# One GpSimd operation for the rests of two tiles, later projections, and a shorter root in a graph layer

**Profiler page.** How to read it: one execution, slowest core, us unless ns; L and a number is a source line. 1 busy time by engine, 2 the same in 40 slices (tenths; PEclk the granted TensorE clock), 3 DMA queues, 4 the chain that set the end, 5 groups by cost and what they waited for, 6 DMA issues and landing times.

```text
span 943.0 us, 10206 instructions
## 1 busy us (share of the span) xinstructions
PE 887.1 (94%) x3096; PEld 548.1 (58%) x3096; DVE 781.2 (83%) x1408; ACT 396.7 (42%) x694; POOL 730.6 (77%) x646
## 2 busy tenths in 40 slices
PE   7789999999999999999999999988999999998970
PEld 7645456666666656666666566645665655665640
DVE  4997976698889889888898889866888887988976
ACT  7841534344335443444335433334334443354432
POOL 7560699887988889888987888777887878889740
PEclk9999999999999999999999999998999999998995
DMA  9999999999999999999999999999999999999500
GB/s 204 231 316 305 315 304 307 322 331 337 326 323 325 353 332 330 318 350 338 325 336 318 346 328 324 299 307 294 314 322 321 342 324 313 330 325 322 161 23 22
DMA packets 283909, 282.02 MB, mean 299 GB/s; under 512 B 9936, under 2 KB 281936, under 8 KB 283856
## 3 DMA queue, kind: packets, MB, share of 16 engines
q1 hardware_dynamic: 147056, 140.99, 52.9%
q10 hardware_dynamic: 133920, 132.53, 47.7%
q0 software_dynamic: 2880, 7.87, 2.8%
HBM read 277.15 MB, written 4.19 MB: 298 GB/s over the span
## 4 chain that ended last, share of the span: by engine, by line
PE 78%; DVE 8%; ACT 5%; ACTq 4%; issue 3%; POOL 1%; DMA 0%; SPq 0%; DVEq 0%
PE psum L909 44%; PE psum L922 10%; PE psum L921 10%; PE psum L923 10%; ACTq L278 4%; DVE a_in L370 2%; PE psum L969 2%; ACT L L697 1%; POOL a_low L829 1%; PE psum L970 1%; ACT L L665 1%; ACT a_high L634 1%; ACT u_squared L669 1%; ACT y L657 1%; PE psum L957 0%
## 5 line engine op out<-in xcount | busy, mean ns | idle before, releaser
L829 POOL TENSOR_TENSOR a_low<-a_in,a_high 128x512 fp32r<-128x512 f32 x472 | 588.9, 1281 | 121.3 <-ACT a_high L634 121.0
L370 DVE STREAM_TRANSPOSE a_in<-a_in 128x2048 f32<-128x2048 f32 x256 | 575.0, 2288 | 90.2 <-DMA a_in<-adj 88.9
L909 PE MATMUL psum<-a_in,L 128*128 128x512 f32 x1104 | 520.1, 599 | 0.0
L634 ACT ACTIVATE a_high<-a_in 128x1024 fp32r<-128x1024 f32 x236 | 246.8, 1056 | 462.0 <-issue 194.8
L909 PEld LDWEIGHTS psum<-a_in,L 128*128 128x128 f32 x1104 | 209.3, 191 | 169.2 <-issue 149.6
L921 PE MATMUL psum<-a_high,L_high 128*128 128x512 f32 x472 | 280.2, 594 | 2.9 <-POOL a_low L829 2.8
L922 PE MATMUL psum<-a_low,L_high 128*128 128x512 f32 x472 | 187.9, 398 | 0.0
L923 PE MATMUL psum<-a_high,L_low 128*128 128x512 f32 x472 | 185.9, 394 | 0.0
L921 PEld LDWEIGHTS psum<-a_high,L_high 128*128 128x128 f32 x472 | 89.7, 190 | 74.0 <-issue 62.8
L922 PEld LDWEIGHTS psum<-a_low,L_high 128*128 128x128 f32 x472 | 89.4, 189 | 66.6 <-issue 55.6
L923 PEld LDWEIGHTS psum<-a_high,L_low 128*128 128x128 f32 x472 | 88.6, 188 | 21.0
(11 more groups left out here) (196 smaller groups left out, 523.8 us busy)
## 6 DMA issues: line engine op xcount, KB each, us to landing
a_in<-adj SPq DMA_DIRECT2D x260, 512.0 KB, 10.7
a_in<-adj ACTq DMA_DIRECT2D x252, 512.0 KB, 12.9
x_rows<-x POOLq DMA_DIRECT2D x32, 128.0 KB, 6.6
x_all<-x SPq DMA_DIRECT2D x28, 128.0 KB, 4.3
out<-y POOLq DMA_DIRECT2D x28, 128.0 KB, 5.7
x_all<-x SPq DMA_DIRECT2D x6, 64.0 KB, 2.4
out<-y SPq DMA_DIRECT2D x6, 64.0 KB, 1.8
x_all<-x ACTq DMA_DIRECT2D x2, 64.0 KB, 2.3
```

Of the source, the lines that this page charges most:

```text
L370: v.transpose(unit, unit).then_inc(unit_turned, 1)
L634: a.activation(a_high[:, h % HIGH_SLOTS, :, :].rearrange("p i (g r) -> p g i r", r=R), a_in[slot][:, :, columns_of(at)].rearrange("p g (i ...
L829: last = g_e.tensor_tensor(a_low[slot][:, :, columns], a_in[slot][:, :, columns], rounded.bitcast(F32), ALU.subtract)
L909: last = t_e.matmul(bank, L[:, UNIT_TILES * w + i, :], a_in[slot][:, :, at + R * i:at + R * (i + 1)], start=begins and i == (SPLIT_TILES i ...
```

**Timings so far.**

| what | before |
|---|---|
| median of 3 runs | 937.28 us (937.17 to 943.62) |
| the profiled execution: own time, span | 945.2 us, 943.0 us |
| PE busy | 887.1 us (94%) |
| DVE busy | 781.2 us (83%) |
| POOL busy | 730.6 us (77%) |
| ACT busy | 396.7 us (42%) |
| HBM read and written | 298 GB/s over the span |
| L829, POOL, one tile of rests, 472 times | 588.9 us, mean 1,281 ns |
| L370, DVE, one unit turned, 256 times | 575.0 us, mean 2,288 ns |
| idle of DVE before L370, most of it for the adj DMA | 90.2 us |

**Reference program.**

```python
def log_map_zero(y):
    n = _norm(y)
    return jnp.arctanh(jnp.clip(n, 0.0, MAX_TANH)) * y / n
def exp_map_zero(v):
    n = _norm(v)
    return jnp.tanh(n) * v / n
def h_mul(x, W):
    return exp_map_zero(log_map_zero(x) @ W)

h = h_add(h_mul(x, embed), embed_bias[None, :])
neigh = exp_map_zero(adj @ log_map_zero(h))          # 8192 x 8192 by 8192 x 128
out = h_mul(jnp.concatenate((x, neigh), axis=1), layer)
out = h_add(out, layer_bias[None, :])
return _layernorm(x + out, axis=-1)
```

**Modification.** GpSimd makes the rests of a unit's two tiles in one operation of 128 x 1024 in place of two of 128 x 512; the rounded parts keep their layout, tile after tile, and are read in the order of the unit. The projections come two units later, and some hooks of the chains move by one or two. The square root takes one cubic and one quadratic step in place of three quadratic ones. The rows of the last block are scaled by VectorE instead of ScalarE, and in the first stage ScalarE runs a one-column Ln or Tanh ahead of the next function that it will need.

```diff
-FIRST_EVEN, EVEN_PE, EVEN_ACT = 30, 17, 16
+FIRST_EVEN, EVEN_PE, EVEN_ACT = 30, 19, 16
-PAIR_PE = dict(project=1)
-PAIR_ACT = dict(lift=0, v_tanh=4, squares=9, log=14, tanh=19,
+PAIR_PE = dict(project=3)
+PAIR_ACT = dict(lift=0, v_tanh=6, squares=9, log=14, tanh=19,
...
-PAIR_DVE = dict(sums=6, y=11, log_argument=16, m_norm=21, coefs=26, residual=AHEAD + 1, variance=AHEAD + 2,
+PAIR_DVE = dict(sums=7, y=11, log_argument=16, m_norm=21, coefs=26, residual=AHEAD + 1, variance=AHEAD + 2,
...
-SHORT_ACT = dict(lift=0, v_tanh=4, squares=7, ...
-SHORT_DVE = dict(sums=6, y=9, ...
+SHORT_ACT = dict(lift=0, v_tanh=5, squares=7, ...
+SHORT_DVE = dict(sums=7, y=9, ...
-LAST_ACT = dict(v_tanh=20, squares=23, log=26, tanh=28)
-LAST_DVE = dict(sums=22, y=25, log_argument=28, m_norm=30, coefs=31, residual=31, variance=31, shift=31)
+LAST_ACT = dict(v_tanh=20, squares=23, log=25, tanh=27)
+LAST_DVE = dict(sums=22, y=25, log_argument=28, m_norm=29, coefs=30, residual=31, variance=31, shift=31)
...
-                v.tensor_scalar(half, clamped, -0.5, None, ALU.mult)
                 step(v.tensor_scalar(guess.bitcast(I32), clamped.bitcast(I32), -0.5, ROOT_GUESS, ALU.mult, ALU.add))
-                for i in range(3):
-                    step(v.tensor_tensor(t, half, guess, ALU.mult))
-                    step(v.tensor_tensor(t, t, guess, ALU.mult))
-                    made = guess if i < 2 or rsq is None else rsq
-                    last = v.scalar_tensor_tensor(out=made, in0=t, scalar=1.5, in1=guess, op0=ALU.add, op1=ALU.mult)
-                    if i < 2:
-                        step(last)
-                return last
+                v.tensor_scalar(half, clamped, -27.0 / 1024.0, None, ALU.mult)
+                step(v.tensor_tensor(t, clamped, guess, ALU.mult))
+                step(v.tensor_tensor(z, t, guess, ALU.mult))
+                step(v.scalar_tensor_tensor(out=t, in0=z, scalar=-10.0 / 3.0, in1=z, op0=ALU.add, op1=ALU.mult))
+                step(v.scalar_tensor_tensor(out=guess, in0=t, scalar=5.0, in1=guess, op0=ALU.add, op1=ALU.mult))
+                step(v.tensor_tensor(t, half, guess, ALU.mult))
+                step(v.tensor_tensor(t, t, guess, ALU.mult))
+                return v.scalar_tensor_tensor(out=guess if rsq is None else rsq, in0=t, scalar=0.5625, in1=guess,
+                                              op0=ALU.add, op1=ALU.mult)
...
+                    if c == PAIRS:
+                        dve.wait_ge(s["shift_made"], c + 1)
+                        for i, t in enumerate(tiles):
+                            last = v.tensor_scalar(y[:, t, :], y[:, t, :], N.scale[:, i:i + 1], N.shift[:, i:i + 1],
+                                                   ALU.mult, ALU.add)
+                        last.then_inc(out_made, 1)
...
+            def prepare(function):
+                n = next(prepared)
+                a.activation(unused[:, n:n + 1], ones[:, :], function)
...
-                run(((12, take_first_log), (13, take_first_tanh)), g)
+                run(((11, lambda: prepare(ACT.Ln)), (12, take_first_log), (12, lambda: prepare(ACT.Tanh)),
+                     (13, take_first_tanh), (13, lambda: prepare(ACT.Ln))), g)
...
             def low(u):
...
-                for i in range(SPLIT_TILES):
-                    columns = slice(at + R * i, at + R * (i + 1))
-                    rounded = a_high[:, h % HIGH_SLOTS, i, :].rearrange("p (g r) -> p g r", r=R)
-                    if i == 0:
-                        pool.wait_ge(high_made, h + 1)
-                    last = g_e.tensor_tensor(a_low[slot][:, :, columns], a_in[slot][:, :, columns],
-                                             rounded.bitcast(F32), ALU.subtract)
+                pool.wait_ge(high_made, h + 1)
+                low_place, unit = (tensor[slot][:, :, columns_of(at)].rearrange("p g (i r) -> p g i r", r=R)
+                                   for tensor in (a_low, a_in))
+                rounded = a_high[:, h % HIGH_SLOTS, :, :].rearrange("p i (g r) -> p g i r", r=R)
+                last = g_e.tensor_tensor(low_place, unit, rounded.bitcast(F32), ALU.subtract)
                 last.then_inc(low_made, 1)
```

More of the change, by code:

```diff
@@ L63 @@
 AHEAD = 2 * PERIOD
-FIRST_EVEN, EVEN_PE, EVEN_ACT = 30, 17, 16
+FIRST_EVEN, EVEN_PE, EVEN_ACT = 30, 19, 16
 STORED = 2
-PAIR_PE = dict(project=1)
-PAIR_ACT = dict(lift=0, v_tanh=4, squares=9, log=14, tanh=19,
+PAIR_PE = dict(project=3)
+PAIR_ACT = dict(lift=0, v_tanh=6, squares=9, log=14, tanh=19,
                 store_0=AHEAD + 5, store_1=AHEAD + 6, store_2=AHEAD + 7, store_3=AHEAD + 8)
-PAIR_DVE = dict(sums=6, y=11, log_argument=16, m_norm=21, coefs=26, residual=AHEAD + 1, variance=AHEAD + 2,
+PAIR_DVE = dict(sums=7, y=11, log_argument=16, m_norm=21, coefs=26, residual=AHEAD + 1, variance=AHEAD + 2,
                 shift=AHEAD + 3)
 PAIR_POOL = dict(rest=26)
-SHORT_ACT = dict(lift=0, v_tanh=4, squares=7, log=10, tanh=13, store_0=21, store_1=22, store_2=23, store_3=24)
-SHORT_DVE = dict(sums=6, y=9, log_argument=12, m_norm=15, coefs=18, residual=21, variance=22, shift=23)
+SHORT_ACT = dict(lift=0, v_tanh=5, squares=7, log=10, tanh=13, store_0=21, store_1=22, store_2=23, store_3=24)
+SHORT_DVE = dict(sums=7, y=9, log_argument=12, m_norm=15, coefs=18, residual=21, variance=22, shift=23)
 SHORT_POOL = dict(rest=19)
-LAST_ACT = dict(v_tanh=20, squares=23, log=26, tanh=28)
-LAST_DVE = dict(sums=22, y=25, log_argument=28, m_norm=30, coefs=31, residual=31, variance=31, shift=31)
+LAST_ACT = dict(v_tanh=20, squares=23, log=25, tanh=27)
+LAST_DVE = dict(sums=22, y=25, log_argument=28, m_norm=29, coefs=30, residual=31, variance=31, shift=31)
 LOAD_X, STORE, LAST_X, SHORT_STORE = 8, 14, 26, 30
@@ L90, in __init__ @@
          self.y_sq) = self.views(far, n, (2,) + 10 * (1,))
+        self.arg_rec = far[:, 2 * n:4 * n]
         self.n = n
@@ L165, in graph_layer @@
         ones = sb("ones", [P, 1])
+        unused = sb("unused", [P, 8])
         b_sq = sb("b_sq", [P, 2])
@@ L381, in root @@
                 half, t, clamped = N.half[:, 0:n], N.norm[:, 0:n], N.clamped[:, 0:n]
-                guess = N.rsq[:, 0:n]
-                v.tensor_scalar(half, clamped, -0.5, None, ALU.mult)
+                guess, z = N.rsq[:, 0:n], N.arg_rec[:, 0:n]
                 step(v.tensor_scalar(guess.bitcast(I32), clamped.bitcast(I32), -0.5, ROOT_GUESS, ALU.mult, ALU.add))
-                for i in range(3):
-                    step(v.tensor_tensor(t, half, guess, ALU.mult))
-                    step(v.tensor_tensor(t, t, guess, ALU.mult))
-                    made = guess if i < 2 or rsq is None else rsq
-                    last = v.scalar_tensor_tensor(out=made, in0=t, scalar=1.5, in1=guess, op0=ALU.add, op1=ALU.mult)
-                    if i < 2:
-                        step(last)
-                return last
+                v.tensor_scalar(half, clamped, -27.0 / 1024.0, None, ALU.mult)
[7 more added lines that the diff above has]
+                                              op0=ALU.add, op1=ALU.mult)
             def norm(N, step, n):
@@ L685, in take_tanh @@
                 a.activation(N.th, N.m_norm, ACT.Tanh).then_inc(s["tanh_taken"], 1)
+            prepared = itertools.count()
+            def prepare(function):
+                n = next(prepared)
+                a.activation(unused[:, n:n + 1], ones[:, :], function)
             def number_stages(p):
@@ L739, in chain @@
                                ("tanh", lambda: take_tanh(N, s, c))) + \
-                    tuple((f"store_{i}", lambda i=i: scale(i)) for i in range(n // STORED))
+                    tuple((f"store_{i}", lambda i=i: scale(i)) for i in range(n // STORED) if c < PAIRS)
             def tail():
@@ L751, in _ @@
                 .then_inc(embed_in, DMA)
+            act.wait_ge(consts_set, 2)
             take_first_log, take_first_tanh, take_h_log = number_stages(0)
```

**Effect.** Slower: a run takes 3.0% more time than it did.

| | before | changed |
|---|---|---|
| median of 4 executions | 937.22 us (936.59 to 943.62) | 967.68 us (958.03 to 971.31) |
| profiled span | 943.0 us | 966.0 us |
| ratio | | 1.0301 (95% interval 1.0252 to 1.035) |
| PE, DVE, POOL busy | 887.1, 781.2, 730.6 us | 890.9, 809.7, 698.7 us |

The kernel became 3% slower, where about 1% faster was forecast. The two profiled executions are not alike: the one before took 945.2 us, 8 us above its median, the changed one 967.8 us, its median, so that the traces show 23 us of a loss of 30 us.

A forecast was written before the change was run, and what follows sets the result against it. The prediction took TensorE to bound the 236 split units and one dependent chain to bound the end. Gains of 8 + 1.2 + 0.7 + 0.5 + 1.5 = 12 us gave 925 us, range 914 to 938 us.

The forecast's parts named there:

- 8 of 25 us: TensorE's wait for the block copied out of PSUM, plus clock: 8 us kept as gain from later projections.
- 23.0 us: TensorE's waits for the copy of a finished block out of PSUM: 12.9 + 10.1 us, in twelve waits.
- The reserve for the long profiled execution: The profiled execution was taken as 6 us longer than the median, one reason to keep only 8 us.
- part of that lateness may only turn into a wait for the rests: At the projections: ScalarE is late because a turned unit was late; named as a reason to keep 8 us.
- 19.5: The part of TensorE's 23.0 us within reach, with about 3.4 us left out for the last wait.
- the joined subtraction: GpSimd's two rests operations joined, in the 236 split units: off the path, so nothing booked.
- the rival named: Joined operation slower per element on GpSimd, 3.6 us a unit, about 1,050 us; slower by over 1% had 0.08.
- The shorter root: In the end chain, ten dependent steps become eight, about 0.4 us less, three times: 1.2 us.
- 2.4 us was forecast: End chain: 1.2 us from roots, 0.7 from last scaling on VectorE, 0.5 from an earlier finish before it.
- tables loaded ahead: At the start, tables loaded ahead together with shorter roots: about 1.5 us.
- The granted clock: Clock of 0.75 and 0.83 behind the projection gaps, worth 5.9 us of the reach.

**Why the prediction was wrong.**

The main cause of the 3% is the place at which TensorE projects a finished block. With those two numbers alone put back (unit 17 and 1 instead of 19 and 3), and all else of the change kept, the kernel took 939.1 us instead of 967.7; the new hook tables alone, put into the kernel before, made it 959.8 us.

- **The forecast booked 8 of 25 us for projections moved two units later, since TensorE waited 23.0 us there for the copied block.** This is the step that failed, in its size and in its sign.
  - The size: the 23.0 us count the same stops twice, 12.9 us in the row of the weight loads and 10.1 us in that of the matmuls, which overlap (at 647.47 us both end one stop, of 3.9 and of 3.4 us). TensorE's matmuls stood still 10.1 us in five stops. The last, behind the last product, was of 1.2 us and not of 3.4, so that some 8.9 us were within reach and not 19.5. The reserve for the long profiled execution was also small: it was 8 us above the median (945.2 us), not 6.
  - The sign: those stops did go, from 10.1 to 1.2 us, but the wait for the rests rose from 2.8 to 30.6 us. Both together went from 12.9 to 31.8 us, and to 23.5 us with the tables alone. The forecast had named this ("part of that lateness may only turn into a wait for the rests") and still put a gain into the sum, as if the other outcome could at worst be zero.
  - What lay behind the stop: ahead of the longest one, ScalarE had been held by two issues of loads, of 3.0 and 3.5 us, before it could copy the block. The loads have little slack in this kernel: they ran at 320 to 335 GB/s while TensorE was 100% busy.
- **That the loads could become slower was not in the forecast at all.** In the kernel before, they also slow down around 600 us (306 GB/s from 600 to 700 us), TensorE stops at a projection for 3.4 us, and they are back at 326 GB/s after it. In the changed kernel they stay slow to the end: 292 GB/s from 700 to 800 us. A load then lands after 15.3 us instead of 11.1, an issue on ScalarE lasts 3.3 us instead of 0.8, and at 811 us the rounding behind two of them starts after 5.8 us without work, and with it the rests.
  - That the later projection brings this about is shown by putting it back; through which link is not. Two links do not hold by themselves. VectorE's sums wait for the projection, 37.4 us in all in the changed kernel; but with only the root's input made twice, one copy in PSUM, and the projections still late, one execution took 933.6 us with that wait at 50.8 us. And TensorE's pause at a projection is not needed for the loads to keep their rate: in the same execution it did not pause at any but the last, and the loads stayed at 331 GB/s from 700 to 800 us.
  - That kernel, with the projections late, took anything from 933.6 to 968.5 us in ten executions. So late projections make the slow stretch likely and long; what starts it in one execution and not in another stays open. With the sums two units later as well, VectorE's wait fell from 43.7 to 13.1 us and the time from 959.8 to 953.0 us, with a range of 939.7 to 959.5 us. Taking the issues off ScalarE to see what they cost could not be read, since the loads then ran at 216 GB/s.
- **Nothing was booked for the joined subtraction, and its being slower per element was the rival named.** The first held: 2.38 us for a unit instead of 2 x 1.28, and 937.4 us when it was put in alone, no difference. The rival was not there; the kernel became slower by another way than the one named.
- **The shorter root was booked as 1.2 us at the end, three times two steps less.** At the end it held: from the start of the last root to the scaling were 1.87 us instead of 2.27, and the chain behind the last product of adj took 28.2 us (937.8 to 966.0) instead of 30.7 (912.3 to 943.0), 2.5 us less for all the edits there, where 2.4 us was forecast. But the forecast did not see that the root's new operation reads two tensors from SBUF. It waited there for rows of GpSimd's subtractions, up to 6.3 us, 45 us in 27 operations that need about 5. With its input made twice, one copy in PSUM, the same operation took 0.18 us. What it cost in time depends on the rest: the old root in the changed kernel gave 954.1 us instead of 967.7, but with the projections back the long operations were still there (2.8 us on 16 columns) at 939.1 us, and the root alone in the kernel before gave 936.8 us.
  - The Trainium skill, "SBUF — State Buffer", section "SBUF: two separate sides", states such a rule: a VectorE operation with two SBUF inputs and a GpSimd operation that reads SBUF exclude each other for a whole instruction. The trace agrees, and shows more: the wait that began within one GpSimd instruction outlasted the next two as well.
- **At the start 1.5 us was expected from tables loaded ahead.** It did not show. The scale of the first half was made at 47.3 us in the changed kernel and at 44.4 us in the one before, but this differs between executions: with the tables of the hooks alone changed, and so the old start, it was 47.7 us, and with the two numbers put back in the changed kernel 44.9 us. In five traces with the tables loaded ahead it was 44.9 to 47.3 us, in four with the start of before 44.3 to 47.7 us.
- **The granted clock, for which 5.9 us stood in the reach,** was 0.978 after and 0.976 before. Nothing came from it.

**What to carry to other kernels.**

A stop of TensorE can stand in two rows, that of the weight load and that of the matmul: count it once. A wait at a synchronisation point is worth its length only if whoever it waited for is not itself late for a reason that stays. Before moving the consumer later, follow the wait back: here ScalarE was late for a turned unit and for its own DMA issues. In a kernel where the loads run close to what they can give, taking slack out of the consumer should be costed with a loss on the other side and not with zero. And a small VectorE operation beside a busy GpSimd should keep one input in PSUM, as most operations of this kernel's chains do.

**What the runs showed of the hardware.**

- The load stream of this kernel ran at different rates. With SyncE filling partitions 0 to 63 and ScalarE 64 to 127 it moved 320 to 335 GB/s over stretches of 100 us; in the late stretch of the changed kernel 282 to 306; with all four quarters issued in turn by SyncE alone 216. The Trainium skill, "SBUF — State Buffer", section "Door 1: The DMA port swizzle", gives about 218 GB/s as the limit of loads that reach only 32 or 64 partitions, which agrees with the 216. By its section "Can I just issue two DMAs to hit both halves?" two such loads at once gain only 6%. Here two queues on the two halves gained about half over one, and the measurement decides. Whether the 216 come from what one load reaches, or from the pace of a single issuer (2.3 us for each issue of SyncE there), no run tells. That the two queues fall out of step in the late stretch would be a cause for its rate between the two; no run tried it.
- In the changed kernel a load's issue on ScalarE took a median of 0.52 us from 100 to 600 us, where loads landed after 11.5 us, and 3.3 us from 640 to 780 us, where they landed after 15.3 us, and the engine's own work stood still for it.
- A VectorE operation with both tensors in SBUF took 3.7 us on 16 columns beside GpSimd operations of 2.4 us, 0.7 us beside operations of 1.3 us, and 0.18 us with one tensor in PSUM.
